# A chain of graph-network passes on one core: second bank for the vector product, half-array pairs, another turn of the final pass, nodes in pairs, attributes copied chunk by chunk

## The chip, the core and the metric

The kernel runs on one core of a Trainium2 chip. The metric is the device time of one execution in microseconds (us). The median of several runs is given with the lowest and the highest; beside them stands one execution that the hardware profiler recorded, and all times of single instructions come from that one.

## What is computed

Four graph layers follow each other on 50,000 nodes with 128 features and 50,000 edges, sorted by their end node. After each layer the result is added to its input and normalised by row. Cut to what matters:

```python
# layer 0: pool, weight, take the maximum over the edges of a node
m = relu(x @ pool_w.T + pool_b)[src] * e_weight[:, None]
x = layernorm(x + segment_max(m, dst) @ lin_w.T + lin_b + bias)
# layer 1: four convolutions with batch norm, then the maximum of the four
x = layernorm(x + relu(max(h1, h2, h3, h4) @ lin1_w + lin1_b))
# layer 2: an equivariant convolution; w is a radial network of each edge
w = (silu(silu(emb @ w0 + b0) @ w1 + b1) @ mlp_w2 + mlp_b2).reshape(-1, 4, MUL)
m0 = w[:, 0] * ss
m1 = w[:, 1][:, :, None] * ss[:, :, None] * Y1[:, None, :]
m2 = w[:, 2][:, :, None] * vv
m3 = w[:, 3] * (einsum('emc,ec->em', vv, Y1) / SQ3)
x = layernorm(x + out_of(segment_sum([m0, m3]), segment_sum([m1, m2])))
# layer 3: a filter of each edge from its 64 attributes, scattered to the start node
filt = ssp(ssp(edge_attr_64 @ W1 + b1) @ W2 + b2)
x = layernorm(x + nodes.at[starts].add(nodes[ends] * filt))
```

## The kernel before

Nodes and edges are padded to NP = 50,176 = 98 chunks (C) of 512 rows (CW), each of four tiles of 128 rows (TPC). The program is a sequence of blocks, with a barrier over all engines between them, and nearly every block is a loop over the 98 chunks. The blocks, with the time that each takes in the profiled execution:

- **Start** (0 to 180 us, lines from 440): constants are loaded. ACT issues one copy of all edge attributes, DRAM to DRAM (`e_att`, line 456). VectorE looks for edges out of order; its result goes to `e_line` in DRAM and comes back as one line of 128 numbers (line 464). Where edges are unsorted the program sorts them; here they are sorted. The keys are then loaded again for other tables (lines 605, 629).
- **First edge pass** (180 to 700 us, lines 775 to 983): layer 0 over the edges. SP loads the weights' row of each chunk (`brd`), POOL gathers rows, TensorE multiplies, VectorE takes the running maximum (a scan along the edges). At its end two tables with one number per node, `nsrc` and `endp_f`, are turned by transposes on TensorE (line 856), which set which node stands at which partition.
- **First node pass** (725 to 1326 us, lines 989 to 1092): adds x, normalises, and stores rows of 130 numbers (520 B: 128 features, `nsrc`, `endp_f`) as the table `t_x1e`. SP loads x, POOL gathers the aggregate, ACT writes `res` (line 1077) and issues the store itself. It waits there until the store of two chunks ago has landed.
- **Four convolution passes** (1349 to 3640 us).
- **Second node pass** (3640 to 4306 us, lines 1402 to 1597): maximum of the four layers, lin1, norm. It gathers rows of `t_x1e` and loads own rows from it.
- **Second edge pass** (4327 to 5090 us, lines 1601 to 1774): layer 2 over the edges, one chunk in each turn. PSUM bank 7 takes the vector product (`w_vv`, line 1669); VectorE multiplies it by the direction (line 1730, to `vy`) and TensorE adds the dot product with `vy` into the same bank (line 1682). Banks 4 and 5 take the two halves A and B of the radial network's last layer (lines 1676, 1678), with the rows `h2s` (64 partitions) as the moving side; bank 6 takes the scalar product (`w_ss`, line 1677). ACT turns banks 4 and 5 into `wA` and `wB` (lines 1711, 1716). VectorE multiplies bank 6 by `wA` (line 1736) and, at the end of its turn, bank 7 by `wB` (line 1751); two scans sum up along the edges. The rows of the sums go out through lines 1657 and 1659. The transposes of the gathered rows (line 1647) use banks 0 and 1 in turn.
- **Third edge pass** (5092 to 6050 us, lines 1777 to 2030): layer 3 over the edges. Filter one is line 1844, filter two lines 1853 and 1855: four times a f32 matmul of 128 columns with `W2` and a bf16 matmul of 128 columns that adds the bias from 9 rows. Keys are turned by line 1876, and rows of equal start are merged by line 1887 (the one-hot products, 8 records for four f32 matmuls). POOL scatters by `t_acc` (line 1806).
- **Final node pass** (6060 to 6750 us, lines 2033 to 2141): per chunk VectorE computes the moments of a row (`stats`, lines 2057 and 2061), the factors from ACT's root (`scales`, 2068 and 2071), adds three lanes of `t_acc` (`add`, 2092), and computes moments and factors again (`scales_out`). ACT has `root` (2106), `double`, `root_out` (2123) and `normalise`, which also issues the store of the result.

The order on an engine is set by `piped(engine, (stage, lag), ...)`: in turn i each stage listed works on chunk i - lag, in the order of the list. Buffers are `slot` = k mod 2 or `lap` = k mod 4 (RING). An f32 matmul stands in the trace as two records.

```python
                piped(dve, (scales, 1), (scales_out, 4), (add, 3), (stats, 0))
                piped(act, (root, 1), (root_out, 4), (double, 2), (normalise, 5))
```

## Time and profile before

| | us |
|---|---|
| median of 3 runs | 6759.48 |
| lowest, highest | 6752.25, 6766.51 |
| profiled execution | 6752.06 |
| its span in the trace | 6750.5 |

The trace holds one row for each instruction: start, duration, engine, line and operation, `out<-in` by the program's names, the shapes, and in square brackets how long the engine had been idle before and what released it. PE is a TensorE matmul, PEld a weight load, DVE VectorE, ACT ScalarE, POOL GpSimd, SP SyncE; SPq and ACTq are DMA issues on those queues. PEclk is TensorE's granted clock as a share of 2.4 GHz, so 0.50 is 1.2 GHz. DMA is the mean busy share of 16 DMA engines. TensorE's records overlap, since its matmuls are pipelined.

### The profile page before, as it was taken

What the parts mean: (1) busy time and instruction counts of PE and PEld (TensorE: products, weight loads), DVE (VectorE), ACT (ScalarE), POOL (GpSimd) and SP (SyncE); (2) the same over time, 40 slices, a digit from 0 to 9 for tenths busy, and PEclk for the clock granted to TensorE, in tenths of its full rate; (3) what the DMA queues carried; (4) which work ended last, traced back from release to release, by engine and by line L of the source; (5) the groups of instructions that cost most, each with busy time, mean ns of one, the idle gap of its engine ahead of it and who ended that gap; (6) DMA issues with size and microseconds to landing.
All of it is one profiled execution on the core that took longest, in us unless ns stands there. A gap on an engine that the chain in (4) does not pass through costs nothing. (4 is left out here: it accounts for less than half of the span.)

```text
span 6750.5 us, 115728 instructions
## 1 busy us (share of the span) xinstructions
PE 4686.1 (69%) x18917; PEld 3081.0 (46%) x18917; DVE 4865.4 (72%) x13184; ACT 3139.2 (47%) x7268; POOL 4027.7 (60%) x3943
## 2 busy tenths in 40 slices
PE   0999100099989988887887888799998888850000
PEld 0677100066656655555555666444445666640000
DVE  2899655488867768887887888777775555547777
ACT  0344333233345544443445777522225666644445
POOL 0777566477756647766774555544444666675554
PEclk9999555555555655555556777799995555555555
DMA  5555699844467768776777999655554555557776
GB/s 173 146 151 152 159 173 162 139 99 102 102 168 195 198 167 196 199 193 166 196 197 228 305 304 307 208 154 154 154 151 89 98 98 97 98 94 188 187 188 169
DMA packets 1204223, 1131.44 MB, mean 168 GB/s; under 512 B 142993, under 2 KB 921077, under 8 KB 1203454
## 3 DMA queue, kind: packets, MB, share of 16 engines
q1 hardware_dynamic: 575444, 588.66, 29.9%
q0 software_dynamic: 169344, 257.95, 23.6%
q10 hardware_dynamic: 459312, 283.66, 13.7%
q14 instruction: 104, 0.85, 0.0%
q8 instruction: 19, 0.31, 0.0%
HBM read 752.50 MB, written 391.32 MB: 169 GB/s over the span
## 5 line engine op out<-in xcount | busy, mean ns | idle before, releaser
L348 POOL DMA_INDIRECT gat<-t_h,pos_i x1176 | 1136.1, 966 | 588.7 <-issue 308.2
L1188 PE MATMUL ps<-gcn_w,scn 128*128 128x128 f32 x3136 | 1180.3, 479 | 116.1 <-DVE scn L1318 102.0
L1188 PEld LDWEIGHTS ps<-gcn_w,scn 128*128 128x128 f32 x3136 | 779.5, 304 | 343.2 <-issue 191.3
L1806 POOL DMA_INDIRECT t_acc<-dev,sidx x392 | 615.2, 1569 | 386.6 <-ACT dev L1946 263.3
L1256 ACT ACTIVATE res<-ps,ndst 128x128 f32<-128x128 f32 x1568 | 448.6, 370 | 507.0 <-PE ps L1190 506.5
L348 POOL DMA_INDIRECT gat<-t_res,pos_i x392 | 369.8, 943 | 384.3 <-PE ps L1647 259.0
L348 POOL DMA_INDIRECT gat<-t_x1e,dpt_i x392 | 370.0, 944 | 333.2 <-DVE lrg L1552 201.9
L348 POOL DMA_INDIRECT gat<-t_res,endp_i x392 | 369.9, 944 | 302.6 <-ACT ps L2116 202.7
L1318 DVE TENSOR_TENSOR_SCAN scn<-mask,scn,ps 128x512 f32<-128x512 f32 (+1 forms) x388 | 495.7, 1278 | 72.4 <-DVE ps L1314 68.8
L348 POOL DMA_INDIRECT gat<-t_agg,endp_i x392 | 381.1, 972 | 246.5 <-issue 111.5
L1166 PE MATMUL ps<-ident,sml 128*4 128x128 f32 x196 | 57.3, 395 | 655.8 <-DVE pos_i L1296 653.3
L348 POOL DMA_INDIRECT gat<-t_x1e,src_i x392 | 399.7, 1020 | 156.3 <-issue 119.1
L348 POOL DMA_INDIRECT gat<-in_x,src_i x392 | 381.0, 972 | 120.9 <-issue 115.1
L1190 PE MATMUL ps<-bias,sq 9*128 9x128 bf16 x1568 | 436.6, 278 | 0.0
L1329 DVE TENSOR_TENSOR dev<-res,czero 128x512 f32<-128x512 f32 x392 | 269.4, 687 | 181.0 <-ACT res L1256 180.6
L1454 PE MATMUL ps<-ident,lrg 128*128 128x128 f32 x1568 | 311.4, 363 | 115.6 <-DVE tmp L1529 98.3
L1170 PE MATMUL ps<-ident,gat 128*128 128x128 f32 x1176 | 319.4, 425 | 48.9 <-DMA gat<-t_h,pos_i 48.0
L2018 DVE TENSOR_TENSOR lrg<-ps,lrg 128x512 f32<-128x512 f32 x98 | 67.8, 692 | 377.3 <-issue 371.1
L1334 DVE TENSOR_TENSOR dev<-dev,ends 128x512 f32<-128x512 f32 x392 | 273.0, 697 | 92.2 <-DVE dev L1329 88.0
L1237 ACT ACTIVATE dev<-dev 128x512 f32<-128x512 f32 x392 | 247.2, 631 | 166.6 <-DVE dev L1334 164.2
L925 DVE TENSOR_SCALAR lrg<-lrg 128x256 bf16<-128x256 bf16 x1568 | 318.6, 293 | 0.0
L1228 ACT ACTIVATE ps<-ps,aff 128x512 f32<-128x512 f32 x294 | 220.2, 749 | 210.9 <-ACT res L1256 116.7
(285 smaller groups left out, 11655.0 us busy)
## 6 DMA issues: line engine op xcount, KB each, us to landing
t_h<-res ACTq DMA_DIRECT2D x392, 256.0 KB
lrg<-t_h SPq DMA_DIRECT2D x392, 256.0 KB
t_acc<-zer SPq DMA_DIRECT2D x294, 256.0 KB
brd<-r_ns SPq DMA_DIRECT2D x294, 256.0 KB
lrg<-t_acc SPq DMA_DIRECT2D x294, 256.0 KB, 5.0
lrg<-e_src SPq DMA_DIRECT2D x196, 256.0 KB, 7.5
t_res<-dev ACTq DMA_DIRECT2D x196, 256.0 KB
lrg<-t_res SPq DMA_DIRECT2D x196, 256.0 KB, 3.1
```

The source lines that it names most:

```text
L348: pool.indirect_dma_start(gat[:, c.lap, t, 0:width], None, table, bass.IndirectOffsetOnAxis(ap=index[:, at:at + 1], axis=0))\
L925: dve.tensor_scalar(hot[:, slot, t, q, :], iota_b, key_f[:, q, bass.ds(k * TPC + t, 1)], None, ALU.is_equal).then_inc(x_i.sem, 1)
L1170: mm = pe.transpose(ps[slot][:, t * P:(t + 1) * P], rows_in, ident[:])
L1188: pe.matmul(ps[4 + slot][:, t * P:(t + 1) * P], scn[:, slot, t * P:(t + 1) * P], gcn_w[:, l, :], start=True, stop=False)
L1190: mm = pe.matmul(ps[4 + slot][:, t * P:(t + 1) * P], sq9[:, slot, t * P:(t + 1) * P], bias9[:, l, :], start=False, stop=True)
L1237: act.activation(dev[:, slot, 1, :], dev[:, slot, 0, :], ACT.Square).then_inc(act_q.sem, 1)
L1256: op = act.activation(res[:, slot, t, 0:D], ps[4 + slot][:, t * P:(t + 1) * P], ACT.Relu, scale=ndst[:, bass.ds(k * TPC + t, 1)])
L1318: dve.tensor_tensor_scan(scn[:, slot, :], mask[:, bass.ds(k * CW, CW)], ps[slot][:], 0.0 if first(k) else scn[:, 1 - slot, CW - 1:CW], ALU ...
L1329: dve.tensor_tensor(tiles(dev[:, slot, 0, :]), res[:, slot, :, 0:D], czero[:, l:l + 1, :].to_broadcast([P, TPC, D]), ALU.subtract)\
L1334: dve.tensor_tensor(tiles(dev[:, slot, 0, :]), tiles(dev[:, slot, 0, :]), ends[:, bass.ds(k * TPC, TPC)].unsqueeze(2).to_broadcast([P, TPC ...
L1454: mm = pe.transpose(ps[l][:, t * P:(t + 1) * P], hin[:, slot, l, t, :], ident[:])
L1806: pool.indirect_dma_start(t_acc[lane], bass.IndirectOffsetOnAxis(ap=sidx[:, at:at + 1], axis=0), summed_rows[:, k % RING, t, :], None, com ...
```

## The change

- **Start and first edge pass.** The one copy of the attributes goes. `e_att` gets 128 rows; SP copies, in the first edge pass and after each load of a weights' row, the 512 columns of that chunk (128 KB) from the input to rows 0 to 63 (to rows 64 to 127, unused, where the edges were sorted by the program). The third edge pass waits for all 98.
- **Nodes in pairs.** `node_rows` and `by_nodes` put nodes 2p and 2p+1 of a group of 256 on partition p, so that x, `t_x1e`, `t_acc` and the result move in pieces of two adjacent rows. The transposes at the end of the first edge pass take every second column accordingly.
- **A second table.** `t_x1` holds the 128 features alone (rows of 512 B). Two more stores per chunk on ACT's queue fill it in the first node pass; the second node pass gathers and loads its own rows from it.
- **Second edge pass.** The vector product goes in turn to banks 7 and 1, and waits for the last use of bank 7 or 1 two chunks ago; the transposes all use bank 0. `mlp_w2A` and `mlp_w2B` lie above each other in one 128x128 table, `h2s` is loaded twice, to partitions 0 to 63 and 64 to 127, and the two radial matmuls follow each other on the two halves of the array's rows, ahead of the scalar product. The scalar product waits for `act_e` of the turn before.
- **Third edge pass.** One bias matmul of 512 columns comes first, then the four f32 matmuls.
- **Final pass.** The order and lags of the stages on VectorE and ACT are others, and the result is built in `dev` in place of `res`.

```diff
-            @block.scalar
-            def _(act):
-                act.dma_start(e_att, a["edge_attr"]).then_inc(copied.sem, 16)
-
...
+                    sp.dma_start(e_att[bass.ds(spare, 64), bass.ds(k * CW, CW)], a["edge_attr"][:, bass.ds(k * CW, CW)])\
+                      .then_inc(copied.sem, 16)
...
-                    act.dma_start(rows_of(t_x1e, k, EXT), res[:, slot, :, 0:EXT]).then_inc(stored[slot].sem, 16)
+                    act.dma_start(node_rows(t_x1e, k, EXT), by_nodes(res[:, slot, :, 0:EXT]))\
+                       .then_inc(stored[slot].sem, 16)
+                    for u in range(2):
+                        act.dma_start(node_rows(t_x1, k)[:, u, :, :], res[:, slot, 2 * u:2 * u + 2, 0:D])\
+                           .then_inc(stored[slot].sem, 16)
...
-                written_out(lambda c: pool_gather(pool, c, t_x1e, dpt_i, EXT, summed_in, per=2))
+                written_out(lambda c: pool_gather(pool, c, t_x1, dpt_i, D, summed_in, per=2))
...
-                    sp.dma_start(h2s[:, slot, :], r_h2[:, bass.ds(k * CW, CW)]).then_inc(ld[slot].sem, 16)
+                    for h in range(2):
+                        sp.dma_start(h2s[64 * h:64 * h + 64, slot, :], r_h2[:, bass.ds(k * CW, CW)])\
+                          .then_inc(ld[slot].sem, 16)
...
-                    if not first(k):
-                        pe.wait_ge(x_d.sem, x_d.at(k))
+                    if not early_chunk(k):
+                        pe.wait_ge(x_d.sem, x_d.at(k - 1))
                     hold(pe, "pe")
-                    pe.matmul(ps[7][:], w["w_vv"][:], xin[:, slot, :], start=True, stop=True,
+                    pe.matmul(vv[slot][:], w["w_vv"][:], xin[:, slot, :], start=True, stop=True,
...
-                        pe.wait_ge(x_c.sem, x_c.at(k))
                     hold(pe, "pe")
-                    pe.matmul(ps[4][:], w["mlp_w2A"][:], h2s[:, slot, :], start=True, stop=True).then_inc(pe_s.sem, 1)
+                    for h in range(2):
+                        pe.matmul(ps[4 + h][:], w["mlp_w2"][64 * h:64 * h + 64, :], h2s[64 * h:64 * h + 64, slot, :],
+                                  start=True, stop=True).then_inc(pe_s.sem, 1)
+                    if not first(k):
+                        pe.wait_ge(act_e.sem, act_e.at(k))
+                        hold(pe, "pe")
                     pe.matmul(ps[6][:], w["w_ss"][:], xin[:, slot, :], start=True, stop=True).then_inc(x_a.sem, 1)
-                    pe.matmul(ps[5][:], w["mlp_w2B"][:], h2s[:, slot, :], start=True, stop=True).then_inc(pe_s.sem, 1)
...
+                    pe.matmul(tiles(ps[2 + slot][:]), ones9[:], bias9[:, L1 + 1:L1 + 2, :].to_broadcast([9, TPC, D]),
+                              start=True, stop=False, skip_group_check=True)
                     for t in range(TPC):
-                        pe.matmul(ps[2 + slot][:, t * P:(t + 1) * P], f1[:, slot, t * P:(t + 1) * P], w["W2"][:],
-                                  start=True, stop=False)
-                        mm = pe.matmul(ps[2 + slot][:, t * P:(t + 1) * P], ones9[:], bias9[:, L1 + 1, :],
-                                       start=False, stop=True)
+                        mm = pe.matmul(ps[2 + slot][:, t * P:(t + 1) * P], f1[:, slot, t * P:(t + 1) * P], w["W2"][:],
+                                       start=False, stop=t == TPC - 1, skip_group_check=True)
...
-                piped(dve, (scales, 1), (scales_out, 4), (add, 3), (stats, 0))
+                piped(dve, (stats, 0), (scales_out, 3), (add, 2), (scales, 0))
...
-                piped(act, (root, 1), (root_out, 4), (double, 2), (normalise, 5))
+                piped(act, (root, 0), (root_out, 3), (double, 1), (normalise, 3))
```

On TensorE one turn of the second edge pass reads as follows before, with the PSUM bank behind `ps` (the loop's body, which the transposes open; the output rows of lines 1657 and 1659 alternate four times):

```order
L1647 MATMUL ps0<-ident,gat 128x128 x4
L1669 MATMUL ps7<-xin,w_w_vv 128x512
L1676 MATMUL ps4<-h2s,w_mlp_w2A 128x512
L1677 MATMUL ps6<-xin,w_w_ss 128x512
L1678 MATMUL ps5<-h2s,w_mlp_w2B 128x512
L1682 MATMUL ps7<-lrg,w_w_dot 128x512
L1657 MATMUL ps3<-w_w_outA,lrg 128x128
L1659 MATMUL ps3<-w_w_outB,lrg 128x128
```

and now:

```order
L1663 MATMUL ps0<-ident,gat 128x128 x4
L1685 MATMUL ps1<-xin,w_w_vv 128x512
L1692 MATMUL ps4<-h2s,w_mlp_w2 128x512
L1692 MATMUL ps5<-h2s,w_mlp_w2 128x512
L1697 MATMUL ps6<-xin,w_w_ss 128x512
L1701 MATMUL ps1<-lrg,w_w_dot 128x512
L1673 MATMUL ps3<-w_w_outA,lrg 128x128
```

Both radial matmuls now stand between the vector product and the scalar product, one bank each, and the vector product has bank 1 in this turn and bank 7 in the next.

On TensorE of the third edge pass the second filter before, behind the merging (line 1887), the first filter and the transposes (line 1866), is a pair of lines 1853 and 1855 that stands four times:

```order
L1887 MATMUL ps<-lrg 128x128 x4
L1844 MATMUL ps<-att,w_W 128x512
L1866 MATMUL ps<-ident,lrg 128x128 x4
L1853 MATMUL ps<-w_W,lrg 128x128
L1855 MATMUL ps<-bias,ones 128x128
```

and now, with the same lines ahead and the turning of the keys behind (`ps<-ident,scn`):

```order
L1906 MATMUL ps<-lrg 128x128 x4
L1863 MATMUL ps<-att,w_W 128x512
L1885 MATMUL ps<-ident,lrg 128x128 x4
L1871 MATMUL ps<-bias,ones 128x512
L1874 MATMUL ps<-w_W,lrg 128x128 x4
L1895 MATMUL ps<-ident,scn 128x128 x4
```

The bias is one matmul of four times the columns, and no bf16 matmul stands between the f32 ones.

On VectorE one turn of the final pass, from the moments of the gathered rows on, before:

```order
L2057 BN_STATS lrg<-gat 128x6 x4
L2061 BN_AGGR lrg<-lrg 128x2 x4
L2068 RECIPROCAL lrg<-lrg 128x4
L2071 SCALAR_TENSOR_TENSOR lrg<-lrg 128x4
L2068 RECIPROCAL lrg<-lrg 128x4
L2071 SCALAR_TENSOR_TENSOR lrg<-lrg 128x4
L2092 TENSOR_TENSOR ps<-ps,lrg 128x512 x3
L2057 BN_STATS lrg<-ps 128x6 x4
```

and now:

```order
L2076 BN_STATS lrg<-gat 128x6 x4
L2080 BN_AGGR lrg<-lrg 128x2 x4
L2087 RECIPROCAL lrg<-lrg 128x4
L2090 SCALAR_TENSOR_TENSOR lrg<-lrg 128x4
L2111 TENSOR_TENSOR ps<-ps,lrg 128x512 x3
L2076 BN_STATS lrg<-ps 128x6 x4
L2080 BN_AGGR lrg<-lrg 128x2 x4
L2087 RECIPROCAL lrg<-lrg 128x4
L2090 SCALAR_TENSOR_TENSOR lrg<-lrg 128x4
```

Before, both pairs of factors stand together behind the moments of the gathered rows; now the first pair there is that of the output, and that of the gathered rows comes at the end of the turn, for the same chunk as the moments at its head.

## Rows read from the trace of the kernel before

**Rows 1.** Table of stretches: stretch, us, busy (count) PE, PEld, DVE, ACT, POOL, PEclk, DMA, GB/s

```profile
200.00:680.00 480.00, 480.00 (x3113) 352.65 (x3111) 463.38 (x1645) 206.57 (x365) 360.04 (x371) 1.00 0.58 151
740.00:1300.00 560.00, 0.00 (x0) 0.00 (x0) 310.61 (x1719) 188.26 (x617) 362.51 (x373) 0.50 0.94 170
3660.00:4290.00 630.00, 524.95 (x2555) 408.88 (x2554) 564.08 (x2283) 499.67 (x1004) 343.19 (x364) 0.74 0.92 305
4340.00:5050.00 710.00, 698.89 (x2784) 353.93 (x2784) 540.94 (x649) 182.77 (x278) 353.51 (x375) 1.00 0.58 154
5120.00:5980.00 860.00, 765.50 (x2740) 525.48 (x2741) 471.31 (x1368) 573.01 (x1187) 564.42 (x360) 0.57 0.54 97
6080.00:6720.00 640.00, 0.00 (x0) 0.00 (x0) 478.23 (x2116) 320.36 (x920) 346.82 (x368) 0.50 0.76 188
```

**Rows 2.** Timeline of the start: start us, us, engine, line, operation, [idle before <- releaser]

```profile
20.47 0.70 ACTq L456 DMA_DIRECT2D e_att<-in_edge_attr  x1
...
49.84 0.57 DVE L461 TENSOR_TENSOR lrg<-lrg 128x392 f32<-128x392 int32 x1 [49.84 <-DMA lrg<-in_dst_row]
...
73.65 0.27 DVE L464 TENSOR_REDUCE sml<-lrg 1x1 f32<-1x128 f32 x1 [22.65 <-DMA lrg<-e_line]
...
77.76 0.36 SPq L605 DMA_DIRECT2D lrg<-in_rows  x1
80.76 0.57 DVE L629 TENSOR_TENSOR lrg<-lrg 128x392 f32<-128x392 int32 x1 [6.66 <-DMA lrg<-in_rows]
```

**Rows 3.** DMA issues, 0 to 180 us: queue, operation, count, KB each, median us to landing

```profile
e_att<-in_edge_attr ACTq DMA_DIRECT2D x1, 12544.0 KB, 49.3
```

**Rows 4.** DMA queues, 740 to 1300 us, ACT's: packets, MB, share of 16 engines

```profile
q10 hardware_dynamic: 46815, 23.61, 14.4%
```

**Rows 5.** Waits of ACT, 740 to 1300 us: us in total, times, longest us

```profile
ACT res L1077 <- DMA t_x1e<-res: 208.7, 53, 11.9
```

**Rows 6.** Timeline of the second edge pass, one turn and the next one's beginning

```profile
4700.56 1.12 PE L1677 MATMUL ps<-xin,w_w_ss 128*128 128x512 f32 x2
...
4702.01 0.70 DVE L1736 TENSOR_TENSOR ps<-ps,lrg 128x512 f32<-128x512 f32 x1 [1.07 <-PE ps L1677]
...
4702.67 1.13 PE L1682 MATMUL ps<-lrg,w_w_dot 128*128 128x512 f32 x2
...
4706.15 1.10 PE L1669 MATMUL ps<-xin,w_w_vv 128*128 128x512 f32 x2
...
4707.93 0.68 DVE L1730 TENSOR_TENSOR lrg<-ps,brd 128x512 f32<-128x512 f32 x1
...
4709.68 0.70 DVE L1736 TENSOR_TENSOR ps<-ps,lrg 128x512 f32<-128x512 f32 x1 [1.07 <-PE ps L1677]
```

**Rows 7.** Source view of the first filter's line: ns min/median/max, first to last start, forms

```profile
L1844 PEld LDWEIGHTS ps<-att,w_W x196: 190/333/338, 5092.7 to 5990.7; 65*128 65x128 f32 x196
```

**Rows 8.** Timeline of the third edge pass, one turn at 1.2 GHz

```profile
5502.09 0.63 PE L1853 MATMUL ps<-w_W,lrg 128*128 128x128 f32 x2
...
5505.48 0.28 PE L1855 MATMUL ps<-bias,ones 9*128 9x128 bf16 x1
...
5505.69 1.11 PE L1876 MATMUL ps<-ident,scn 128*128 128x128 f32 x4
...
5508.13 2.05 PE L1887 MATMUL ps<-lrg 128*128 128x128 f32 x8 [1.33 <-DVE lrg L2018]
```

**Rows 9.** Timeline of the final pass: ACT's two roots and VectorE behind them

```profile
6408.14 0.30 ACT L2106 ACTIVATE lrg<-lrg,epsq 128x4 f32<-128x4 f32 x1 [3.46 <-DVE lrg L2061]
6408.34 0.28 ACT L2123 ACTIVATE lrg<-lrg,epsc 128x4 f32<-128x4 f32 x1
6408.58 0.18 DVE L2068 RECIPROCAL lrg<-lrg 128x4 f32<-128x4 f32 x1 [0.57 <-ACT lrg L2106]
```

66 lines of the change are left out of this document (37 added, 29 removed).

## The prediction

> **What bounds the kernel now.** The program is a row of passes over 98 chunks with a barrier between them, so I read each pass by itself and add the differences up. First comes the table of stretches [rows 1], one line for a stretch in each of the six passes that the change touches; in each line the reader should look for the engine whose busy time is nearest to the length, then at the clock and the DMA share. The first edge pass has VectorE at 463 of 480 us (TensorE reads as full there, but by overlapping records at full clock). The first node pass has no engine above 363 of 560, but the DMA engines at 0.94: it is bound by transfers. The second node pass has VectorE at 564 of 630. The second edge pass has TensorE at 699 of 710, at full clock. The third edge pass has TensorE at 766 of 860, at a mean clock of 0.57, so mostly at 1.2 GHz. The final pass has VectorE at 478 of 640, and nobody else nearer. Then I read the start in order of time [rows 2, 3], the DMA queues and the wait of the first node pass [rows 4, 5], and one turn of each of the other passes in order of time [rows 6 to 9]. The sums are made against the profiled execution, 6752.1 us, which lies 7 us below the median of the three runs shown.
>
> **Start: the large copy leaves.** The copy of 12.5 MB is issued at 20.5 us and takes 49.3 us [rows 2, 3]. Beside it a 196 KB load takes until 49.84, and VectorE then waits 22.65 us more for a line of 128 numbers, until 73.65 [rows 2]. What a load costs without the copy stands 4 us later: issued at 77.76, used at 80.76, 3.0 us. New: 21 + 3.0 for the keys, 1.2 for two VectorE operations of 0.57 us, then 3.0 for the store and 3.0 for the load of the line gives 31.2 in place of 73.65: **-42 us**. If the small copies ahead of the line need 8 us more it is -34; if each of the three transfers takes half as long, -47.
>
> **First edge pass: the copy arrives here.** It comes as 98 pieces of 128 KB on SP's queue, behind the load of the weights' row. SP has nothing else to do but that load, two chunks ahead, and a piece occupies the queues for 49.3/98 = 0.5 us of a turn of about 5.2, at a DMA share of 0.58 [rows 1, 3]. VectorE hides it. Without that cover it would cost 98 x 0.5 = 49 us; I take **+3**. SP's one more read of a register is nothing; that POOL's gathers land later is hidden by the ring of four chunks.
>
> **First node pass: more to store.** ACT's queue has 46815 packets, 512 to a chunk, so 91 chunks, and 0.144 x 16 x 560 / 46815 = 27.6 ns of an engine for each [rows 4]. The node pairs halve the number of packets of the load of x and of the store of the extended rows, 256 of 1 KB each. No row has a packet of that size: its price lies between 27.6 (only the count matters) and 55.2 ns (only the bytes), and I take 42, the middle. That is 2 x (256 x 42 - 512 x 27.6) = -6.8 us. The two new stores of the plain rows read SBUF in pieces of 512 B that lie 520 B apart, so they stay 512 packets: +14.1. Together +7.4 us of one engine, 0.46 us on 16, in each of 98 chunks at a share of 0.94: **+42 us**, between 0 and +81. A gain is excluded, since bytes only grow. ACT's two more issues fall into its idle time (188 busy of 560).
>
> **Second node pass.** Its gather and its own rows read 512 B for 520. VectorE bounds it: **0**, at best -2 from the transfers.
>
> **Second edge pass.** One turn [rows 6]: VectorE's product with wA starts at 4702.01 and at 4709.68, 7.67 us apart. Its work until the next vector product is done ends at 4707.93 + 0.68, so 6.60, and 1.07 are a wait for TensorE's scalar product. On TensorE that product starts at 4700.56 and the dot at 4702.67, with the second radial matmul between: 2.11 for two, 1.05 each. The change puts both radial ones ahead of it, on halves of the array. Each f32 matmul is two records, and the first half's second must follow its first. If the second half starts beside that, the pair takes three of four, 1.58 us; if wholly beside it, 1.05; if it doesn't, 2.11. With the two banks the vector product no longer waits for VectorE's last reading of the one bank; I take 0.1 for that handover, since one from ACT to VectorE takes 0.14 (6408.58 less 6408.14 and 0.30 [rows 9]). Two ways round bound the turn. TensorE alone: 7.67 - 0.1 - 0.53 = 7.04. And a loop through both engines that needs two turns: VectorE 6.60, handover 0.14, dot to next vector product 4706.15 - 4702.67 - 0.1 = 3.38, then vector product, pair and wait for the scalar one, 1.05 + 1.58 + 1.45: 14.2, 7.1 a turn. 98 x (7.67 - 7.1) = **-55**; wholly beside -81; not at all -9. TensorE stays over 0.9 busy, so I leave its clock full. The doubled load of h2 goes on SP's queue at a share of 0.58, two chunks ahead: nothing.
> The Trainium skill, TensorEngine Tiling (Array Packing), Key Properties, says that different tiles can execute weight loads and matmuls in parallel, which gives the -81; TensorE: Matmul & The Clock Gate, The mechanism, says that matmuls keep strict program order, which with two records for each speaks for three of four. No row here has two matmuls on different halves in succession.
>
> **Third edge pass.** A turn takes (5990.7 - 5092.7)/97 = 9.26 us [rows 7]. At 1.2 GHz the second filter goes from 5502.09 to 5505.69, 3.60 us [rows 8], with f32 and bf16 matmuls in turn; four f32 matmuls that follow each other take 2.05 at most (dedupe, 8 records). The four bias matmuls, 0.21 each, become one of 512 columns: between 0.21 and 0.84, I take 0.5. Saved: 3.60 - 2.05 - 0.5 = 1.05 a turn, on the turns at 1.2 GHz, some 0.86 of the time. With TensorE denser I also expect more time at 2.4 GHz: in the second node pass, with f32 matmuls behind each other, the clock is 0.74 [rows 1]. I take 1.05 x 80 turns = 84 plus 28 for the clock: **-112**. If the clock never rises, all 98 turns save 1.05, 103 in sum, but the 0.14 of the time that is now at 2.4 GHz, 126 us, grows by up to its double; with 0.58 of that, 73, only -30 is left; if it stays up, POOL and ACT come next, 4 x 564.42/360 = 6.3 us and 573.01/93 = 6.2 us busy, with 1.33 of handover 7.6 a turn: -163.
>
> **Final pass.** VectorE now waits 0.57 us in each turn, for ACT's first root [rows 9]. In the new order its next work needs ACT's second root, which ends at 6408.34 + 0.28; with the same 0.14 behind it, 6408.76 in place of 6408.58: +0.18, times 98 = +18. The two factors are then apart, and the second has no wait, as now. Two turns less at the ends are worth between nothing and 14; their work remains, so I take -3: **+15**. Packets of 1 KB free DMA time that nobody waits for (0.76).
>
> **Sum**: -42 + 3 + 42 + 0 - 55 - 112 + 15 = -149, so 6752 - 149 = 6603.
>
> **Rivals.** (1) The half-array pair runs one behind the other: no row shows the contrary. 6603 + 46 = 6649. (2) The clock of the third edge pass stays up: for it speaks that the turns with it are the short ones; against it that a shorter turn leaves TensorE less to do. 6603 - 51 = 6552. (3) It never rises: 6603 + 82 = 6685. (4) Slower: the stores of the first node pass take over as the bound. ACT already waits 208.7 us for them in 53 of 91 chunks [rows 5]. Stores are two chunks deep, so where ACT waits one lands in 2 x 6.15 - 2.07 = 10.2 us. If landing grows with ACT's packets, 768 for 512, it is 15.3, the turn (15.3 + 2.07)/2 = 8.7, and the pass +250 in place of +42: 6811. It makes the kernel slower once a set of stores takes over 14 us. Against it: the engines, not the stores' queue, are full, and the loads get fewer packets.
>
> **How the numbers follow.** The forecast has 0.55, rival 1 0.15, rival 2 0.12, rival 3 0.08, rival 4 0.06, anything else of either sign 0.04. The likeliest time is 6603. The range takes in the bounds of the second and third edge pass and of the first node pass, but not all at once: 6530 to 6700. A measurement tells 0.2%, 13 us, from no change; slower by that is rival 4 with part of the rest, 0.07; within it 0.03; faster 0.90.
>
> **What would show it.** VectorE's first comparison near 24 us and its line near 31. In the first edge pass a turn still of 5.2. In the first node pass a longer turn by 0.4 with a DMA share of 0.94 or more; if the share falls and ACT's wait grows, rival 4. In the second edge pass the starts on TensorE: if scalar product minus first radial matmul is 1.6 us I am right, 1.05 or 2.1 say otherwise. In the third the second filter at 2.5 us or less, and the mean clock above 0.57. In the final pass VectorE's wait 0.75 in place of 0.57. I am wrong if another engine takes the 1.07 back, if the DMA shares don't add up as priced, or if the clock of the second edge pass falls.

## The result, and the profile after

The changed kernel takes 6479.02 us (median of 4 runs, 6476.55 to 6484.4) against 6756.31 us (median of 4 runs, 6752.25 to 6766.51): a ratio of 0.9588, with a 95% interval from 0.9572 to 0.9605. The profiled execution took 6480.68 us, its span 6479.1. The forecast was 6603 us, in a range from 6530 to 6700. The gain is 271 us between the two profiled executions, where 149 was forecast.

A pass is measured here from its first instruction to the first one of the next pass. Both traces give, in us:

| stretch | before | after | difference | forecast |
|---|---|---|---|---|
| start | 171.8 | 133.0 | -38.8 | -42 |
| first edge pass | 545.7 | 547.3 | +1.6 | +3 |
| first node pass | 621.2 | 607.7 | -13.5 | +42 |
| four convolution passes | 2283.2 | 2290.3 | +7.1 | 0 |
| second node pass | 695.9 | 696.1 | +0.2 | 0 |
| second edge pass | 771.8 | 678.3 | -93.5 | -55 |
| third edge pass | 959.1 | 801.1 | -158.0 | -112 |
| final pass | 701.7 | 725.4 | +23.7 | +15 |

In the first node pass part of the difference lies behind the last gather and isn't the change's; that is taken up with e16 and e17.

The table of stretches of the changed kernel, with the columns of [rows 1], for the same six passes:

```profile
160.00:640.00 480.00, 479.32 (x3101) 351.43 (x3100) 463.30 (x1645) 206.66 (x365) 358.63 (x373) 1.00 0.66 176
700.00:1260.00 560.00, 0.00 (x0) 0.00 (x0) 315.29 (x1746) 194.07 (x636) 365.33 (x377) 0.50 0.94 216
3620.00:4250.00 630.00, 526.24 (x2553) 410.36 (x2554) 563.99 (x2278) 499.86 (x1005) 340.54 (x361) 0.74 0.90 302
4290.00:4900.00 610.00, 572.80 (x2722) 317.33 (x2719) 526.53 (x638) 170.93 (x275) 353.76 (x375) 1.00 0.69 196
4980.00:5700.00 720.00, 519.68 (x2580) 366.98 (x2579) 497.62 (x1415) 597.33 (x1233) 576.84 (x367) 0.83 0.65 119
5780.00:6450.00 670.00, 0.00 (x0) 0.00 (x0) 482.85 (x2131) 322.57 (x925) 350.34 (x372) 0.50 0.61 181
```

The first node pass moves 216 GB/s where it moved 170, at the same DMA share of 0.94. The third edge pass has its clock at 0.83 for 0.57, and TensorE is no longer its fullest engine: 520 of 720 us, where ACT has 597 and POOL 577.

The start, as in [rows 2] (timeline):

```profile
22.55 0.57 DVE L466 TENSOR_TENSOR lrg<-lrg 128x392 f32<-128x392 int32 x1 [22.55 <-DMA lrg<-in_dst_row]
...
34.59 0.27 DVE L469 TENSOR_REDUCE sml<-lrg 1x1 f32<-1x128 f32 x1 [10.89 <-DMA lrg<-e_line]
```

VectorE starts at 22.55 and has its line at 34.59; 24 and 31.2 were forecast.

One turn of the second edge pass, TensorE and VectorE, as in [rows 6]:

```profile
4601.41 0.60 PE L1663 MATMUL ps<-ident,gat 128*128 128x128 f32 x4
...
4601.85 1.02 PE L1685 MATMUL ps<-xin,w_w_vv 128*128 128x512 f32 x2
...
4602.80 1.13 PE L1692 MATMUL ps<-h2s,w_mlp_w 64*128 64x512 f32 x4
...
4603.86 1.12 PE L1697 MATMUL ps<-xin,w_w_ss 128*128 128x512 f32 x2
...
4605.14 1.10 PE L1701 MATMUL ps<-lrg,w_w_dot 128*128 128x512 f32 x2 [0.15 <-DVE lrg L1749]
4605.31 0.70 DVE L1755 TENSOR_TENSOR ps<-ps,lrg 128x512 f32<-128x512 f32 x1 [0.32 <-PE ps L1697]
...
4608.30 0.59 PE L1685 MATMUL ps<-xin,w_w_vv 128*128 128x512 f32 x1
```

From the first radial record at 4602.80 to the scalar product at 4603.86 are 1.06 us, for both radial matmuls: the second costs nothing. VectorE's wait for the scalar product is 0.32 in this turn, where it was 1.07 in each; from 4290 to 4900 us it stands 44 times, in about every second turn, and comes to 14.0 us. The turn is 6.5 and 6.9 in alternation, 6.68 on average.

The second bank shows too. Before, the vector product stood 0.15 us behind the end of VectorE's last use of bank 7, and 0.74 behind the start of the transposes (4705.41 to 4706.15, its row in [rows 6]):

```profile
4705.30 0.70 DVE L1751 TENSOR_TENSOR ps<-ps,lrg 128x512 f32<-128x512 f32 x1
...
4705.41 0.60 PE L1647 MATMUL ps<-ident,gat 128*128 128x128 f32 x4
```

Now it is 0.44 (4601.41 to 4601.85).

The third edge pass at 1.2 GHz, the second filter and the matmul behind it, as in [rows 8]:

```profile
5406.83 0.60 PE L1871 MATMUL ps<-bias,ones 9*128 9x512 bf16 x1
...
5407.36 2.08 PE L1874 MATMUL ps<-w_W,lrg 128*128 128x128 f32 x8
...
5409.23 1.06 PE L1895 MATMUL ps<-ident,scn 128*128 128x128 f32 x4
```

The filter takes 5409.23 - 5406.83 = 2.40 us for 3.60; 2.5 or less was forecast. Two more rows of the turn in [rows 8] tell where the 1.20 were, one f32 matmul behind a bf16 one:

```profile
5502.87 0.80 PE L1853 MATMUL ps<-w_W,lrg 128*128 128x128 f32 x2
...
5503.60 0.28 PE L1855 MATMUL ps<-bias,ones 9*128 9x128 bf16 x1
```

It took 0.73 us to the next start, and now four in succession take 5409.23 - 5407.36 = 1.87, 0.47 each. So some 0.9 of the 1.20 are gone from the f32 matmuls, and 0.3 from the bias (0.53 for four times 0.21).

The final pass, as in [rows 9]:

```profile
6110.97 0.30 ACT L2125 ACTIVATE lrg<-lrg,epsq 128x4 f32<-128x4 f32 x1 [3.67 <-DVE lrg L2080]
6111.17 0.29 ACT L2142 ACTIVATE lrg<-lrg,epsc 128x4 f32<-128x4 f32 x1
...
6111.60 0.18 DVE L2087 RECIPROCAL lrg<-lrg 128x4 f32<-128x4 f32 x1 [0.77 <-ACT lrg L2142]
```

VectorE waits 0.77 us for the second root, and no longer 0.57 for the first; 0.75 was forecast.

### The profile page after: what moved, and what is told of

The parts are those of the page before. It is cut to its first block and busy times, and to the rows that moved or that the text cites. A ratio compares the mean times of both kernels' runs of the same rounds, so it can differ in the third digit from the quotient of the medians.

```text
span 6479.1 us, 116332 instructions
## 1 busy us (share of the span) xinstructions
PE 4299.1 (66%) x18623; PEld 2880.1 (44%) x18623; DVE 4866.7 (75%) x13184; ACT 3131.8 (48%) x7268; POOL 4019.9 (62%) x3943
## 5 line engine op out<-in xcount | busy, mean ns | idle before, releaser
L354 POOL DMA_INDIRECT gat<-t_x,dpt_i x392 | 370.1, 944 | 333.2 <-DVE lrg L1565 201.9
L1467 PEld LDWEIGHTS ps<-ident,lrg 128*128 128x128 f32 x1568 | 250.0, 189 | 149.4 <-issue 141.7
```

What stands on the lines that cost most here:

```text
L354: pool.indirect_dma_start(gat[:, c.lap, t, 0:width], None, table, bass.IndirectOffsetOnAxis(ap=index[:, at:at + 1], axis=0))\
L1467: mm = pe.transpose(ps[l][:, t * P:(t + 1) * P], hin[:, slot, l, t, :], ident[:])
```

## The experiments

Each kernel below is the changed kernel with one edit, unless said otherwise. They ran on other chips than the two profiles above. The passes repeat there within 5 us, except the first node pass, in which the changed kernel took 608 us on one chip and 597 on another (e17), and 586 to 593 in kernels that leave that pass alone; and the convolution passes, 2276 to 2291. So each is read by its own pass; totals are medians.

### The first node pass: pairs, and the second table

e1, single rows again:

```diff
-    return table[bass.ds(k * CW, CW), 0:width].rearrange("(u p v) d -> p u v d", u=2, v=2)
+    return table[bass.ds(k * CW, CW), 0:width].rearrange("(t p) d -> p t d", p=P)
...
```

What is left out does the same to `by_nodes`, to the transposes at the end of the first edge pass and to the stores of the second table.

> The changed kernel with the nodes in single rows again everywhere (x, both tables and its transposes in the first node pass; lanes and result in the final pass); all else as changed. Theory P (packets cost on the DMA engines as the prediction priced them): the first node pass, 608 us in the changed kernel, grows by 2 x (512 x 27.6 - 256 x 42) ns on 16 engines in 98 chunks, 42 us, to 650. Theory N (only the number of packets costs): 608 + 86 = 694. Theory L (the pass waits for the gathers of one much-used row, and neither packets nor bytes set its time): 608. Final pass: 725 by every theory of mine, since its loads are early; a fall to some 702 would make the pairs the cause of its growth. Total 6479 + 42 = 6521 by P, 6565 by N, 6479 by L.

6513.85 us. First node pass 643.7, against 587 to 590 in e3 and e4 on the same chip: 55 more (42 by P, 86 by N, 0 by L). Final pass 725.3: the pairs do nothing there.

e2, without the second table:

```diff
-                    for u in range(2):
-                        act.dma_start(node_rows(t_x1, k)[:, u, :, :], res[:, slot, 2 * u:2 * u + 2, 0:D])\
-                           .then_inc(stored[slot].sem, 16)
...
-                written_out(lambda c: pool_gather(pool, c, t_x1, dpt_i, D, summed_in, per=2))
+                written_out(lambda c: pool_gather(pool, c, t_x1e, dpt_i, EXT, summed_in, per=2))
```

> The changed kernel without the second table: no extra stores in the first node pass, and the second node pass gathers and loads its own rows of 520 B from the first table again. By the prediction's price the two stores cost 14.1 us of an engine, 0.88 on 16: the first node pass falls from 608 by 86 to 522. If stores ride along free beside the gathers, as the measured pass suggests: 600 to 608. The second node pass stays at 696 (VectorE), at most 2 more. Total 6393 by the first, 6471 to 6479 by the second.

6408.33 us. First node pass 545.4, 43 less than e3 and e4: half of the 86 that follow from the prediction's price, and not free either. Second node pass 696.4: the table brings it nothing. The price of a single packet was not far off. POOL's and ACT's queues in e2, 700 to 1210 us (packets, MB, share of 16 engines):

```profile
q0 software_dynamic: 12120, 24.83, 40.5%
...
q10 hardware_dynamic: 25010, 24.49, 13.9%
```

A packet of 1 KB takes 0.139 x 16 x 510 / 25010 = 45 ns of an engine, where I had taken 42 between bounds. But with these stores gone the DMA share falls to 0.88, and POOL's gathers follow each other at (1199.3 - 680.6)/391 = 1.33 us, near the 1.28 of the first edge pass. So I read the pass as standing on POOL more than on transfers there, by which less than the price comes back; no run tested that.

e16 undoes both, e17 is the changed kernel, on one chip:

> The changed kernel with nodes in single rows and without the second table: the first node pass is that of the kernel before, all else as changed. If the two effects add (pairs -55 by e1, stores +43 by e2, against 589 us of the changed pass on this chip): 589 + 55 - 43 = 601. If the pairs gain less where the stores are fewer, since the pass then goes by POOL's rate (5.3 us a turn in e2, 1.26 for a gather): 560 to 590. Packets of a gather take 355 ns of an engine in the kernel before and 272 in the changed one; if that fall comes from the change, 355 here; if from the chip or from the day, 272.

> The changed kernel itself, beside e16 on the same chip: 589 us in the first node pass, 725 in the final pass, 6455 in all.

e16: 6473.65 us, first node pass 606.4. e17: 6466.59 us, first node pass 597.2 (8 over what I expected; this chip is slower there than that of e1 to e4), final pass 724.3. By the passes the two edits together take 9 us off, by the medians of four runs 7. The two effects add: 597.2 + 55 - 43 is 609, for 606.4. The queues from 700 to 1210 us, e16:

```profile
q0 software_dynamic: 11055, 22.65, 43.7%
q1 hardware_dynamic: 56348, 43.94, 34.3%
q10 hardware_dynamic: 43527, 21.96, 14.8%
```

and e17:

```profile
q0 software_dynamic: 11349, 23.28, 36.9%
q1 hardware_dynamic: 35770, 45.08, 31.8%
q10 hardware_dynamic: 68757, 44.51, 27.4%
```

POOL starts 347 gathers in this stretch in e16 and 355 in e17, so a chunk takes 5.88 and 5.75 us. Of 16 engines one chunk takes, by share x 16 x that time: ACT's stores 13.9, then 25.2 us (+11.3; 10.7 were forecast); the loads 32.3, then 29.3 (-3.0; forecast -3.4); the gathers 41.1, then 33.9 (-7.2; forecast 0). A packet of a gather takes 323 ns in e16 and 265 in e17; it took 269 in e1 and 273 in e2, so either part alone brings it down. Why was not tried.

The length of this pass has to be read with care. From the first gather to the last it is 583.2 us in the kernel before and also in e16, which has the same code here; in the changed kernel it is 574.9 on the first chip and 560.6 in e17. But behind the last gather the pass goes on for 37.4 us in the kernel before and for 22.6 in e16, 32.2 and 35.9 in the changed kernel. So 15 us come and go at the end of the pass under the same code. The -13.5 and the -9 show that the forecast +42 did not come, and no size more exact than that; up to the last gather the pass became shorter by 8 and by 23 us. What sets the end was not tried.

### The second edge pass: halves and banks

e5, both radial matmuls on the first half:

```diff
-                        pe.matmul(ps[4 + h][:], w["mlp_w2"][64 * h:64 * h + 64, :], h2s[64 * h:64 * h + 64, slot, :],
+                        pe.matmul(ps[4 + h][:], w["mlp_w2"][0:64, :], h2s[0:64, slot, :],
```

> The changed kernel, but both radial matmuls of the second edge pass read the first half (rows 0 to 63 of weights and of h2): the same size, the same order, the same tile for both; the result of half B is therefore that of half A. If the halves of the array let the two run beside each other (pair 1.06 us in the changed kernel's trace): now 2.11, and the pass, with one pair in each way round through both engines that spans two turns, grows by 0.53 us a turn, from 678 to 730 (TensorE's own work bounds it at 7.3 a turn, 738). If it was the neighbourhood of two short f32 matmuls and not the halves: still 678. Total 6479 + 52 less 22 for this chip's faster first node pass.

6494.4 us, the pass 721.4. The pair on one half, and the scalar product behind it:

```profile
4605.10 1.98 PE L1692 MATMUL ps<-h2s,w_mlp_w 64*128 64x512 f32 x4
...
4607.01 1.13 PE L1697 MATMUL ps<-xin,w_w_ss 128*128 128x512 f32 x2
```

It takes 1.91 us, 1.06 on two halves. So the halves are what lets them run beside each other, and that is worth 43 us. (Half B's result is that of half A in this run; the work is the same in size.)

e6, the scalar product between them:

```diff
-                    for h in range(2):
-                        pe.matmul(ps[4 + h][:], w["mlp_w2"][64 * h:64 * h + 64, :], h2s[64 * h:64 * h + 64, slot, :],
-                                  start=True, stop=True).then_inc(pe_s.sem, 1)
+                    pe.matmul(ps[4][:], w["mlp_w2"][0:64, :], h2s[0:64, slot, :], start=True, stop=True)\
+                      .then_inc(pe_s.sem, 1)
...
                     pe.matmul(ps[6][:], w["w_ss"][:], xin[:, slot, :], start=True, stop=True).then_inc(x_a.sem, 1)
+                    pe.matmul(ps[5][:], w["mlp_w2"][64:128, :], h2s[64:128, slot, :], start=True, stop=True)\
+                      .then_inc(pe_s.sem, 1)
```

> The changed kernel with the scalar product between the two radial matmuls, each on its half, two banks as changed. If an f32 matmul on one half runs only beside its neighbour on the other half: nothing overlaps, TensorE's work is 7.3 us a turn, the pass 678 + 60 = 738, but VectorE gets the scalar product one matmul earlier, so it is TensorE alone that bounds; if the half B still starts beside the scalar product: 678 to 690.

6519.77 us, the pass 740.6, TensorE busy without a gap (600.00 of 600 us). With a full matmul between them the halves don't overlap: in e6 each of the three starts 1.05 us behind the last. The two banks without the pair give 31 of the 93 us, which is the 0.3 us a turn read above. e5 lies 19 us below e6 though nothing overlaps on the halves there either; the pair's order, ahead of the scalar product, or the 1.91 for 2.11 are what differs, and they were not taken apart.

e11, one bank, the pair kept:

```diff
-        vv = [ps[7], ps[1]]
+        vv = [ps[7], ps[7]]
...
-                    if not early_chunk(k):
-                        pe.wait_ge(x_d.sem, x_d.at(k - 1))
+                    if not first(k):
+                        pe.wait_ge(x_d.sem, x_d.at(k))
```

> The changed kernel with one bank for the vector product (the wait for the product with wB of the turn before), the half-array pair kept. By the prediction's 0.1 us a turn for the second bank: 678 + 10 = 688. By the way round through one bank, worked out from the trace before (0.15 handover, vector product 1.05, pair 1.05, wait for the scalar product 1.45, VectorE from its product with wA to the end of that with wB 3.99, in sum 7.69 a turn): 678 + 99 = 777, so that the pair alone would be worth nothing and all of the gain needs the second bank.

6551.62 us, the pass 775.2: as slow as before the change. TensorE's timeline shows the vector product waiting for VectorE's last use of the bank:

```profile
4603.97 0.70 DVE L1770 TENSOR_TENSOR ps<-ps,lrg 128x512 f32<-128x512 f32 x1 [0.24 <-DVE lrg L1764]
...
4604.81 1.10 PE L1685 MATMUL ps<-xin,w_w_vv 128*128 128x512 f32 x2 [1.42 <-DVE ps L1770]
```

The time that the pair frees on TensorE comes back as this wait. The pair alone is worth nothing, the bank alone 31 us, both 93.

### The third edge pass: order, merging, clock, and POOL

e3, the old second filter:

```diff
-                    pe.matmul(tiles(ps[2 + slot][:]), ones9[:], bias9[:, L1 + 1:L1 + 2, :].to_broadcast([9, TPC, D]),
-                              start=True, stop=False, skip_group_check=True)
                     for t in range(TPC):
-                        mm = pe.matmul(ps[2 + slot][:, t * P:(t + 1) * P], f1[:, slot, t * P:(t + 1) * P], w["W2"][:],
-                                       start=False, stop=t == TPC - 1, skip_group_check=True)
+                        pe.matmul(ps[2 + slot][:, t * P:(t + 1) * P], f1[:, slot, t * P:(t + 1) * P], w["W2"][:],
+                                  start=True, stop=False)
+                        mm = pe.matmul(ps[2 + slot][:, t * P:(t + 1) * P], ones9[:], bias9[:, L1 + 1, :],
+                                       start=False, stop=True)
```

> The changed kernel with the second filter of the third edge pass as before (f32 and 128-column bf16 bias matmul in turn, four times). If the filter is the whole cause of that pass's fall: 801 back to 959 us, granted clock from 0.83 back to 0.57, total 6479 + 158 = 6637. If only the directly saved 1.05 us a turn came from it and the clock rose by something else in the change: the pass at 801 + 103 = 904 with a clock above 0.7, total 6582.

6611.11 us, the pass 952.7 with the clock at 0.57: the filter is the cause of 152 of the 158 us.

e7 and e7b, four bias matmuls of 128 columns, all ahead of the f32 ones (e7 with `start=True` on each, e7b as below):

```diff
-                    pe.matmul(tiles(ps[2 + slot][:]), ones9[:], bias9[:, L1 + 1:L1 + 2, :].to_broadcast([9, TPC, D]),
-                              start=True, stop=False, skip_group_check=True)
+                    for t in range(TPC):
+                        pe.matmul(ps[2 + slot][:, t * P:(t + 1) * P], ones9[:], bias9[:, L1 + 1, :],
+                                  start=t == 0, stop=False, skip_group_check=True)
```

> The changed kernel, but the bias of the third edge pass's second filter comes as four bf16 matmuls of 128 columns, all ahead of the four f32 ones: the order of the change without the merging. If what costs is the change between bf16 and f32 in turn, the pass stays near 801 us (up to 0.3 us a turn more: 830). If the number of bias matmuls costs, it goes most of the way back to 953. Granted clock 0.83 in the first case, near 0.6 in the second.

> As e7, four bf16 bias matmuls of 128 columns ahead of the four f32 ones, but only the first of them starts the bank (in e7 each did, and the bias of three of four tiles was lost). The pass as in e7, 803 us, clock 0.83: the order and not the merging is what counts. If the merging counts as well, over 830.

6459.48 and 6456.74 us, the pass 802.8 and 801.6. The merging is worth nothing; all lies in the order. In the old one the type changes at each matmul, and the two that add to the same columns follow each other; the runs change both at once, so which of them costs is not shown. (The two records of an f32 matmul follow each other on the same columns in either order.)

e9, one more f32 matmul in TensorE's idle time:

```diff
-                    pe.wait_ge(levelled.sem, levelled.at(4 * k + 4))
                     if not first(k):
                         pe.wait_ge(spread_back.sem, spread_back.at(k))
+                        hold(pe, "pe")
+                    pe.matmul(tiles(ps[6][:]), ident[:], gcn_w[:], start=True, stop=True)
+                    pe.wait_ge(levelled.sem, levelled.at(4 * k + 4))
```

> The changed kernel with one more f32 matmul of 512 columns in each turn of the third edge pass, into the bank that the transposes overwrite, while TensorE waits for ACT (1.05 us at 2.4 GHz, work that nobody reads). If the turns over 6.9 us of the changed kernel are TensorE at 1.2 GHz because it had idled, the extra work keeps the clock up: granted clock over 0.95, turn 6.9, pass 801 - 50 = 750, total 50 less. If the extra work only costs: 98 x 1.05 = 103 more on the turns in which TensorE bounds, pass 840 to 900.

6467.22 us, and the pass stays at 801.8, where I had expected 750 if the clock was what held it. That theory falls here. The stretch from 5250 to 5640 us of the changed kernel, and below it that of e9:

```profile
5250.00:5640.00 390.00, 288.57 (x1363) 203.36 (x1363) 263.02 (x763) 321.29 (x660) 318.84 (x203) 0.79 0.67 119
```

```profile
5250.00:5640.00 390.00, 279.96 (x1467) 174.31 (x1466) 267.39 (x760) 318.92 (x653) 314.05 (x201) 0.98 0.65 118
```

The clock is 0.98 for 0.79, and POOL has done 201 scatters for 203. POOL in the changed kernel, two scatters in order of time, and all of them (ns min/median/max, first to last start; then what ended its idle time, us and times):

```profile
5098.94 1.56 POOL L1825 DMA_INDIRECT t_acc<-dev,sidx  x1 [0.30 <-issue]
5100.80 1.56 POOL L1825 DMA_INDIRECT t_acc<-dev,sidx  x1 [0.30 <-issue]
...
L1825 POOL DMA_INDIRECT t_acc<-dev,sidx x392: 1554/1556/2076, 4991.3 to 5745.6; - x196
...
  ACT dev L1965: 83.6, 1
  DMA t_acc<-dev,sidx: 43.6, 84
```

A scatter follows the last one by 1.86 us at best, four in a turn: 7.44. Over the whole pass they go at (5745.6 - 4991.3) x 4 / 391 = 7.72 a turn, and the 0.28 more are in the main waits for the landing of POOL's own earlier scatters (43.6 us in 84 times). For its data, which ACT writes, POOL waits once, for the first. So it sets the pace from its first scatter to its last, 754 of the pass's 801 us. TensorE's first turns still go at 6.9 us, about 24 of them and 29 in e9, which I read as the buffers between it and POOL filling up; then its turns follow POOL's, 7.7 on average.

e13, e14 and e15 take a scatter away (the fourth tile of each chunk is not added, so the result lacks it); e14 has the matmul of e9 besides, and e15 the filter of e3:

```diff
-                for i in range(TILES):
-                    k, t = i // TPC, i % TPC
+                for i in range(LANES * C):
+                    k, t = i // LANES, i % LANES
...
-                    pool.wait_ge(lanes[lane].sem, lanes[lane].at(16 * len(range(lane, TILES, LANES))))
+                    pool.wait_ge(lanes[lane].sem, lanes[lane].at(16 * C))
```

> The changed kernel with three of the four scatters of each chunk in the third edge pass (the rows of the fourth tile are not added; all else as changed). Theory Q: POOL, which issues a scatter every 1.86 us (1.56 and a gap of 0.30), 7.44 a turn, bounds the changed pass; with three it is 5.6, and TensorE's and ACT's turn is left, partly at 1.2 GHz: the pass between 98 x 6.9 + 70 = 745 and 801. Theory K: the clock bounds it: still 801.

> As e13, and with the extra f32 matmul of e9, which held the clock at 0.98. By theory Q both covers are gone: a turn of 6.9 throughout, the pass near 745, and less than e13 by what the clock costs. If something else bounds it (ACT's store buffers, loads): 780 or more.

> The old second filter (as e3) with three scatters per chunk. The pass was 953 us in e3 with turns of 10.1 us at 1.2 GHz, far over POOL's 7.44: by theory Q nothing changes, 953, since TensorE bounded it; if POOL's scatters held that one up too, it falls.

6368.09, 6354.98 and 6601.82 us; the pass 712.1, 708.9 and 945.7. e13 is 89 us below the changed kernel, and further than I had expected (745): POOL bounds the changed pass. Its table of stretches:

```profile
4990.00:5600.00 610.00, 416.31 (x2396) 287.39 (x2394) 463.62 (x1333) 549.53 (x1154) 413.72 (x267) 0.96 0.64 124
```

The clock is at 0.96 without any extra work, and POOL now waits for its data 79 times (206.4 us). It is POOL that holds TensorE up in the changed kernel, and TensorE's clock falls where it then waits. The pass of e14 is 3 us below that of e13. That little is what the clock still costs once POOL is out of the way, and 3 us are within what this pass varies by. Under the old filter (e15) POOL's scatter costs 7 us, so there TensorE was the bound, as the prediction had it.

### Start and final pass

e8, the one copy at the start again:

```diff
+            @block.scalar
+            def _(act):
+                act.dma_start(e_att[0:64, :], a["edge_attr"]).then_inc(copied.sem, 16)
...
-                    sp.dma_start(e_att[bass.ds(spare, 64), bass.ds(k * CW, CW)], a["edge_attr"][:, bass.ds(k * CW, CW)])\
-                      .then_inc(copied.sem, 16)
```

> The changed kernel with the one copy of the attributes at the start on ACT's queue again, and none in the first edge pass. If the copy held up the small loads: the start goes from 133 back to 172 us, the first edge pass from 547.3 to 545.7, all else the same. If the start became shorter by something else (fewer constants to load, say): below 160.

6489.97 us. Start 170.5 for 133.0, first edge pass 545.8 for 547.3: as expected.

e4, the old order and lags of the final pass:

```diff
-                piped(dve, (stats, 0), (scales_out, 3), (add, 2), (scales, 0))
+                piped(dve, (scales, 1), (scales_out, 4), (add, 3), (stats, 0))
...
-                piped(act, (root, 0), (root_out, 3), (double, 1), (normalise, 3))
+                piped(act, (root, 1), (root_out, 4), (double, 2), (normalise, 5))
```

> The changed kernel with the stages of the final pass in the old order and with the old lags, on VectorE and ACT; pairs and the result built in the other buffer stay. If the order is the cause of the pass's growth from 702 to 725 us (VectorE waits for the second root and not the first): 702, VectorE's wait back at 0.57 us a turn, total 6455. If the pairs or the buffer are: still 725, total 6479. By the prediction's price (0.18 a turn less 3): 710.

6437.58 us, the final pass 701.4, as before the change. VectorE's wait for the root over 5750 to 6380 us:

```profile
DVE lrg L2087 <- ACT lrg L2125: 51.6, 91, 0.6
```

It is 0.57 a turn again. The new order is a loss of 24 us; pairs and buffer have no part in it.

### A kernel that beats both

e12 is the changed kernel with e2 and e4, and with the lesson of e7b in the four convolution passes, whose matmuls alternate in the same way:

```diff
-                        pe.wait_ge(dve_s.sem, dve_s.at(k + 1))
                         wait_loads(pe, slot, n, 1)
...
                         for t in range(TPC):
-                            pe.matmul(ps[4 + slot][:, t * P:(t + 1) * P], scn[:, slot, t * P:(t + 1) * P],
-                                      gcn_w[:, l, :], start=True, stop=False)
-                            mm = pe.matmul(ps[4 + slot][:, t * P:(t + 1) * P], sq9[:, slot, t * P:(t + 1) * P],
-                                           bias9[:, l, :], start=False, stop=True)
+                            pe.matmul(ps[4 + slot][:, t * P:(t + 1) * P], sq9[:, slot, t * P:(t + 1) * P],
+                                      bias9[:, l, :], start=t == 0, stop=False, skip_group_check=True)
+                        pe.wait_ge(dve_s.sem, dve_s.at(k + 1))
+                        hold(pe, "pe")
+                        for t in range(TPC):
+                            mm = pe.matmul(ps[4 + slot][:, t * P:(t + 1) * P], scn[:, slot, t * P:(t + 1) * P],
+                                           gcn_w[:, l, :], start=False, stop=t == TPC - 1, skip_group_check=True)
```

> The changed kernel without the second table (as e2: first node pass 545), with the final pass in the old order (as e4: 701), and in the four convolution passes the bf16 bias matmuls ahead of the f32 ones and of the wait for the sums, so that they fall into TensorE's idle time (0.99 us a turn). If alternation of bf16 and f32 costs there what it cost in the third edge pass (3.6 us for 2.05 and the bias), TensorE gives up the bound to VectorE (434 of 550 us busy), a turn of 5.84 becomes 4.9 to 5.2 in three passes and less falls in the first: 2288 - 150 to 2288 - 330. Total near 6455 - 43 - 23 - 240 = 6150, between 6050 and 6250. If the order is worth nothing there: 6390.

6273.12 us (6271.93 to 6279.08), 0.9315 of the kernel before, interval 0.93 to 0.9331. First node pass 545.7, final pass 701.2, convolution passes 2170.4, 120 less, where I had expected 150 to 330. The edit does two things there, it changes the order and it moves the bias ahead of the wait, and no run parts them. Here too I had looked for the next bound at VectorE only. The last convolution pass in the changed kernel, and below it in e12:

```profile
3050.00:3450.00 400.00, 356.38 (x1180) 229.28 (x1180) 325.53 (x440) 184.98 (x439) 291.46 (x304) 0.50 0.75 196
```

```profile
2900.00:3300.00 400.00, 282.01 (x1263) 221.42 (x1261) 343.38 (x468) 196.30 (x470) 304.90 (x313) 0.51 0.80 207
```

TensorE falls from 356 to 282 busy of 400, with its clock still low. But 313 gathers in 400 us are one in 1.28, 5.1 a turn, and each takes 0.94 and a gap of 0.30, 1.24 at the least. POOL waits for no more than 4.6 us for TensorE in this stretch, and TensorE's transposes wait 95.1 us for gathers. So I read POOL as the next bound there too; no run took a gather away.

## Why the prediction was wrong, point by point

The direction was right, the size was short by 122 us, 271 for 149, and the range ended 51 us above the measured median. The sum of the misses: first node pass -55.5, third edge pass -46, second edge pass -38.5, final pass +8.7, convolution passes +7.1, start +3.2, first edge pass -1.4.

- **Start.** Right: -38.8 for -42. The line came 3 us later than forecast, and e8 makes the start 37.5 longer again.
- **First edge pass.** Right: +1.6, hidden as forecast.
- **First node pass.** The step that failed is "+7.4 us of one engine ... +42". The stores cost 11.3 us of engine time more where I had 10.7, the loads 3.0 less for 3.4. But the sum took the gathers' packets at their old price, and those fell by 7.2 us a chunk (e16 to e17). What was left, 1.1 us on 16 engines, is 0.07 a turn, and the DMA share rose from 0.93 to 0.96, which is 0.19 the other way. That the gathers' packets took less is measured; its cause stays open. "A gain is excluded, since bytes only grow" was wrong: a row in the queue table is the time that a packet occupies an engine beside others, not a price of its bytes. Rival 4, the stores as the new bound, did not come: ACT waits 115.8 us for them, for 208.7 in [rows 5].
- **Second node pass.** Right: VectorE bounds it.
- **Second edge pass.** The mechanism, a loop through both engines that needs two turns, was right, and its terms were mis-sized. The sum had 14.2 us; the trace has 13.40 from one vector product to the next but one (4601.85 to 4615.25), 6.7 a turn. "The pair takes three of four, 1.58 us" was 1.06, wholly beside each other. From the dot product to the next vector product it is 3.16 (4605.14 to 4608.30) for 3.38, and the vector product takes 0.95 for 1.05. "I take 0.1 for that handover" was the second of these: the one bank held TensorE up by 0.3 in each turn, and e6 gives 31 us for it. e11 adds that in the kernel before the way through the one bank was as long as the turn, and would have taken back all of the pair. This case's trace agrees with the Trainium skill, TensorEngine Tiling (Array Packing), Key Properties, that different tiles can execute in parallel, with 1.06 us for the pair and 1.91 in e5. The Trainium skill's TensorE: Matmul & The Clock Gate, The mechanism, has matmuls in strict program order; from that I had read a pair of 1.58, and no run shows that. The order of the starts does not forbid the overlap.
- **Third edge pass.** "Saved: 1.05 a turn" was near: 1.20, from 3.60 to 2.40 at 1.2 GHz. The step that failed is "plus 28 for the clock": the mean clock went from 0.57 to 0.83, and where POOL is out of the way (e13) to 0.96 and the pass to 712, 247 us below that of the kernel before. What kept the gain at 158 is a bound that the forecast left out of its turn, POOL at 7.72. Rival 2's number, -163, lies beside the measured -158 by luck: its clock of 1.00 did not come, and its 7.6 was POOL's busy time plus a handover on TensorE, where the rows have POOL's busy time, POOL's own gap and its wait for its own scatters.
- **Final pass.** Right in kind: the wait is the 0.77 that I forecast at 0.75. The turn grew by 0.27 us (7.02 to 7.29, by ACT's first roots), not 0.18; 0.20 of that is the wait. VectorE also idles ahead of its moments of the gathered rows (line 2076, 13.2 us in 44 times from 5780 to 6450), where it didn't before; no run shows why. 98 x 0.27 is 26, for 23.7 measured, so the ends gave some 3 us back, as forecast.
- **Convolution passes.** +7.1 is no effect of the change: the changed kernel has 2283.5 in e17.

## What to carry to other kernels

Price an engine by the time from one of its instructions to the next and not by its busy time: POOL read as 0.80 busy in the third edge pass and was full. Where two resources close the same loop (an array half and a bank), free both: the pair alone gave nothing, the bank alone 31 us, together 93. Where an accumulation mixes bf16 and f32 matmuls, issue all of one kind first (152 us in the third edge pass); putting those whose data are early ahead of the wait went with it in e12 and wasn't priced by itself. And before a few us of a pass are put down to a change, look where in the pass they lie.

## What the runs showed of the hardware

- Two f32 matmuls of 64 rows and 512 columns on different halves of the array take 1.06 us together at 2.4 GHz (changed kernel), 1.91 on the same half (e5). With a full matmul between them they don't overlap (e6).
- At 1.2 GHz four f32 matmuls of 128 columns with a bf16 one behind each take 3.60 us, and 2.40 with the bias ahead (changed kernel); one bias matmul of 512 columns or four of 128 make no difference to the pass (801.1 and 801.6, e7b).
- POOL issues an indirect gather of 128 rows every 1.24 us at best and a scatter with addition every 1.86, of which 0.30 is a gap that counts as idle. The first edge pass (1.28 for a gather) and the last convolution pass of e12 (1.28) go near that rate; the scatters of the changed kernel go at 1.93 on average, as some of them wait for an earlier one to land.
- In e7 `start=True` stood on each of the four bias matmuls, on different columns of one bank, and the result was off by a relative 0.065; with it on the first alone (e7b, e12) the sum was whole. The Trainium skill, PSUM — Partial Sum Buffer, The four PSUM rules, has it that a matmul that starts a group clears the marks of its whole 2 KiB bank, so that what comes next overwrites. e7 agrees with that: by this rule the bias of three of the four tiles is lost, though no run looked at the tiles one by one.
- The time that a packet of a gather occupies a DMA engine (share x 16 x length / packets of POOL's queue) was 343 ns in the kernel before and 323 in e16, and 251 to 273 in e1, e2, e3, e17 and the changed kernel, with the same gathers. What sets it stays open.
